# Centred output projections, a redone opening, and norm biases as separate products, in a four-layer cross-attention kernel

## What was changed

Seven norms (all but 2 and 6) no longer centre x by a product of its own. The output weights ahead of them are centred once, in the kernel: VectorE sums each weight column block (`centre_sum`) and subtracts the mean (`centre_sub`). The centred tile is opened by the centring matrix times `xb`, the old x with the projection's bias, and closed by the products of the centred weights. Where the residual itself is needed later (layer 1, layer 3), the uncentred projection is computed as well (`project`) and added by VectorE (`residual`).

The bias of a norm is copied along the positions by ScalarE (`lnb`). The first products of the stage behind it are then taken from `lnb` and from the scaled `xn`, both into one accumulation; y is still made for the later products, except in norms 7 and 8.

The opening has 11 fill products for 17, another order of its steps, and no fill between its scores. The order of PSUM tiles and the places of a few preparation steps, copies and fill products are changed to fit.

```diff
@@ -246,12 +249,12 @@
             return sem(f"tile_taken{TI[name] % 4}"), TI[name] // 4 + 1
-        LN_X = {0: "proj0", 1: "proj1", 2: "proj2", 3: "proj3", 4: "proj4", 5: "h3", 6: 5, 7: "proj5", 8: "proj6"}
+        LN_X = {2: "proj2", 6: 5}
         def x_ready(part):
             return gone(part) if isinstance(part, str) else at("y_ready", part, 1)
-        WARM_START = 17
+        WARM_START = 11
         WARM_C, WARM_V, WARM_Y, WARM_QR = 2, 2, 6, 4
         def warm(pe, bank, times):
...
@@ -284,10 +294,88 @@
             last.then_inc(sem("tile_full"), 1)
+        CENTRED = {0: (0, 4), 1: (0, 8), 3: (8, 1), 4: (0, 4), 5: (4, 4), 7: (8, 1), 8: (9, 4)}
+        CENTRE_IN_TAIL = {(0, 0): (0,), (0, 2): (1,), (1, 0): (7,), (1, 2): (8,)}
+        def centred(k, i):
+            first, _ = CENTRED[k]
+            return wo0[:, 128 * i:128 * i + 128] if k == 0 else W[0][:, 128 * (first + i):128 * (first + i) + 128]
+        def centred_all(k):
+            first, count = CENTRED[k]
+            ap = wo0[:, :] if k == 0 else W[0][:, 128 * first:128 * (first + count)]
+            return ap.rearrange("p (i e) -> p i e", e=128)
+        def out_weights(k):
...
+        def centre_sum(dve, k):
+            name = {0: "w0_in", 1: "w1s_in", 3: "w2_in", 4: "w2_in", 5: "w2_in", 7: "w3_in", 8: "w3_in"}[k]
+            dve.wait_ge(sem(name), 16)
+            dve.wait_ge(*at("w_centred", 0, list(CENTRED).index(k)))
+            dve.tensor_reduce(wmean[:, 0:CENTRED[k][1]], out_weights(k), AX.X, ALU.add).then_inc(sem("w_sum"), 1)
+            dve.wait_ge(*at("w_sum", 0, 1 + list(CENTRED).index(k)))
+            dve.tensor_scalar(wmean[:, 0:CENTRED[k][1]], wmean[:, 0:CENTRED[k][1]], -1.0 / D, None, ALU.mult).then_inc(sem("w_mean"), 1)
+        def centre_sub(dve, k):
+            count = CENTRED[k][1]
+            read_before = {3: "proj0", 4: "c1", 5: "c1", 7: "c3", 8: "c1"}
+            if k in read_before:
+                dve.wait_ge(*tile_full(read_before[k]))
+            dve.wait_ge(*at("w_mean", 0, 1 + list(CENTRED).index(k)))
+            dve.tensor_tensor(centred_all(k), out_weights(k), wmean[:, 0:count].unsqueeze(2).broadcast_to([128, count, 128]), ALU.add)\
+               .then_inc(sem("w_centred"), 1)
+        def xb_ready(k):
+            return {0: at("xb_ready", 0, 1), 1: gone("proj0"), 3: at("xb_ready", 0, 2), 4: at("xb_ready", 0, 3),
+                    5: at("xb_ready", 0, 4), 7: at("xb_ready", 0, 5), 8: gone("proj5")}[k]
+        def out1_weights(i):
+            return w1("s", "o", 128 * i, 128 * i + 128)
+        def ln_open(pe, k):
+            pe.wait_ge(*tile_free(f"c{k}"))
+            pe.wait_ge(*xb_ready(k))
+            pe.wait_ge(*centre_done(k))
+            pe.matmul(tile(f"c{k}"), center, xb[:, :], start=True, stop=False, skip_group_check=True)
+        def ln_terms(pe, k, rhs, lo, hi):
+            for i in range(lo, hi):
+                last = pe.matmul(tile(f"c{k}"), centred(k, i), rhs[:, i, :], start=False, stop=(i + 1 == CENTRED[k][1]),
+                                 skip_group_check=True)
+            if hi == CENTRED[k][1]:
+                last.then_inc(sem("tile_full"), 1)
+        def project(pe, name, weights, rhs, lo, hi, count):
+            if lo == 0:
+                pe.wait_ge(*tile_free(name))
+            for i in range(lo, hi):
+                last = pe.matmul(tile(name), weights(i), rhs[:, i, :], start=(i == 0), stop=(i + 1 == count), skip_group_check=True)
+            if hi == count:
+                last.then_inc(sem("tile_full"), 1)
         def ln_pe(pe, k, before=None, warm_v=WARM_V):
-            warm_tile(pe, f"c{k}", WARM_C)
-            pe.wait_ge(*x_ready(LN_X[k]))
-            dense(pe, f"c{k}", [(center, x[:, :])])
+            if k == 6:
+                pe.wait_ge(*tile_free("c6"))
+                pe.wait_ge(*lnb_ready(5))
+                pe.matmul(tile("c6"), center, lnb[:, :], start=True, stop=False, skip_group_check=True)
+                warm(pe, 4, 2)
+                pe.wait_ge(*xn_ready(5))
+                pe.matmul(tile("c6"), center, xn[:, :], start=False, stop=True, skip_group_check=True).then_inc(sem("tile_full"), 1)
+            elif k in LN_X:
+                warm_tile(pe, f"c{k}", WARM_C)
+                pe.wait_ge(*x_ready(LN_X[k]))
+                dense(pe, f"c{k}", [(center, x[:, :])])
             if before:
                 before(0)
...
@@ -296,9 +384,19 @@
             if before:
                 before(1)
+        LN_BIAS = {0: "l1b1", 1: "l1b2", 2: "l1b3", 3: "l2b", 4: "l2b", 5: "l2b", 6: "l3b1", 7: "l3b2", 8: "l3b3"}
+        def lnb_ready(k):
+            return at("lnb_ready", 0, k + 1)
+        def xn_ready(k):
+            return gone(f"c{k}")
         def ln_act(act, k):
             act.wait_ge(*tile_full(f"c{k}"))
             act.activation(sq[:, :], tile(f"c{k}"), ACT.Square).then_inc(sem("ln_sq"), 1)
...
@@ -306,13 +404,23 @@
         def ln_dve(dve, k, dst, g, b):
             dve.wait_ge(*at("ln_rec", k, 1))
+            if k == 6:
+                dve.wait_ge(*at("y_ready", 5, 1))
             dve.scalar_tensor_tensor(xn[:, :], tile(f"c{k}"), bcol(g), rstd[:, :], ALU.mult, ALU.mult).then_inc(*taken(f"c{k}"))
             dve.wait_ge(*gone(f"c{k}"))
-            dve.tensor_scalar(dst[:, :], xn[:, :], bcol(b), None, ALU.add).then_inc(sem("y_ready"), 1)
-        def add_to_x(dve, name, b):
+            if k < 7:
+                dve.tensor_scalar(dst[:, :], xn[:, :], bcol(b), None, ALU.add).then_inc(sem("y_ready"), 1)
+        def residual(dve, name, b, before):
             dve.wait_ge(*tile_full(name))
-            dve.scalar_tensor_tensor(x[:, :], tile(name), bcol(b), x[:, :], ALU.add, ALU.add).then_inc(*taken(name))
+            dve.wait_ge(*before)
+            dve.scalar_tensor_tensor(xb[:, :], tile(name), bcol(b), xb[:, :], ALU.add, ALU.add).then_inc(*taken(name))
+        def with_bias(act, b, before):
+            act.wait_ge(*before)
+            act.activation(xb[:, :], x[:, :], ACT.Identity, bias=bcol(b)).then_inc(sem("xb_ready"), 1)
         def prep_pe(pe, n, j):
...
@@ -429,7 +537,7 @@
                                      ALU.mult, ALU.add).then_inc(sem("rep_split"), 1)
-        START = [("k", 0), ("k", 1), ("k", 2), ("r", 3), ("k", 3), ("r", 4), ("r", 5), None, ("v", 0), ("v", 1), ("v", 2)]
+        START = [("k", 0), ("k", 1), ("k", 2), ("r", 3), ("k", 3), ("r", 4), ("r", 5), ("v", 0), None, None, ("v", 1), ("v", 2)]
         START_STEPS = [step for step in START if step]
...
@@ -494,6 +602,11 @@
             for bank, part in QUERIES:
                 pe.matmul(PS[:, bank, part], split_bias(f"qr{n}"), split_ind(part), start=True, stop=False,
                           skip_group_check=True)
+            pe.wait_ge(*lnb_ready(4 * n - 1))
+            pe.matmul(PS[:, 4, 0:S], wcol(n, "qr", 0), lnb[:, :], start=False, stop=False, skip_group_check=True)
+            for g in range(1, 4):
+                pe.matmul(PS[:, 3, S * g:S * (g + 1)], wcol(n, "qr", g), lnb[:, :], start=False, stop=False, skip_group_check=True)
+            pe.matmul(PS[:, 3, GQ:GQ + LEFT], wcol(n, "ql"), lnb[:, S - LEFT:S], start=False, stop=False, skip_group_check=True)
         def cross_q_pe(pe, n, src):
             pe.matmul(PS[:, 4, 0:S], wcol(n, "qr", 0), src[:, :], start=(n == 0), stop=True, skip_group_check=True)\
...
@@ -602,8 +715,6 @@
                               skip_group_check=True).then_inc(sem("left_moved"), 1)
                 if n and i not in VALUES and (i < 8 or i % 2 == 0) and i < END[0] + AHEAD:
                     warm(pe, 6, 1)
-                if n == 0 and len(START) <= i < END[0] + AHEAD:
-                    warm(pe, 6, 2)
                 if i + 1 - AHEAD in END[:3]:
                     nm_pe(pe, n, END.index(i + 1 - AHEAD))
...
@@ -621,13 +732,10 @@
             for k in range(4 * NT - BATCH, 4 * NT):
                 pv_pe(pe, n, k // NT, k % NT)
             sums_pe(pe, n, 2)
-            name = ("proj0", "proj4", "proj6")[n]
-            pe.wait_ge(*tile_free(name))
+            ln_open(pe, 4 * n)
             for p, (lo, hi) in enumerate(PIECES):
                 pe.wait_ge(*at("on8", n, p + 1))
-                for g in range(lo, hi):
-                    last = pe.matmul(tile(name), wcol(n, "co", g), O8[:, g, :], start=(g == 0), stop=(g == 3))
-            last.then_inc(sem("tile_full"), 1)
+                ln_terms(pe, 4 * n, O8, lo, hi)
...
@@ -703,6 +813,9 @@
                 if i + 1 in END:
                     negated_maxima(dve, n, END.index(i + 1))
             for p, (lo, hi) in enumerate(PIECES):
+                for k in CENTRE_IN_TAIL.get((n, p), ()):
+                    centre_sum(dve, k)
+                    centre_sub(dve, k)
                 part = piece_cols(p)
                 dve.wait_ge(*at("sums8", n, p + 1))
...
@@ -755,8 +868,14 @@
         def self_pe(pe, src):
             for name, b0 in (("q", 0), ("k", 2)):
                 for i in range(8):
```

(156 more changed lines are left out.)

36 lines of the change are left out of this document (27 added, 9 removed).

## What the kernel has to compute

```python
# x: (8, 100, 128), ctx: (8, 1444, 96), all float32; 16 heads in every attention
# layer 0: cross attention alone
x = attn(x @ Wq, ctx @ Wk, ctx @ Wv) @ Wo + bo
# layer 1: each norm ahead of its part (head size 64)
h = h + self_attn(ln1(h)) @ wo1 + bo1
h = h + cross_attn(ln2(h), ctx) @ wo2 + bo2
lin, gate = split(ln3(h) @ w_ff1 + b_ff1)
h = h + lin * gelu(gate) @ w_ff2 + b_ff2
# layer 2: each norm behind its part (head size 8), one shared gain and bias
x = ln(x + self_attn(x) @ w_so + b_so)
x = ln(x + cross_attn(x, y) @ w_co + b_co)
x = ln(x + relu(relu(x @ w1 + b1) @ w2 + b2) @ w3 + b3)
# layer 3: each norm ahead of its part (head size 8), causal and padding masks
x = x + self_attn(ln1(x)) @ proj_w + proj_b
x = x + cross_attn(ln2(x), enc) @ out_w + out_b
x = x + gelu(ln3(x) @ mlp1_w + mlp1_b) @ mlp2_w + mlp2_b
# ln(x) = (x - mean) * rsqrt(var + 1e-5) * gain + bias
```

## The kernel as it stood

| | |
|---|---|
| time, median of 3 runs | 328.7 us |
| time of the profiled execution | 328.83 us |
| span of its slowest core | 327.0 us |
| spans of the eight cores | 325.7 to 327.0 us |
| granted TensorE clock, mean of a core | 0.995 to 1.000 |
| busy: PE, DVE, ACT, POOL | 94%, 57%, 51%, 19% |
| the chain that ended last: PE, DVE, ACT | 78%, 15%, 5% |

### One profiled run, no edit

One profiled execution on the slowest core, in us unless ns is written; L12 is line 12 of the kernel. 1 busy time (PEld: TensorE's weight loads), 2 busy tenths in 40 slices (PEclk: granted clock), 3 DMA queues, 4 the chain that ended last, 5 costly groups with the idle time before them and its releaser, 6 DMA issues.

```text
span 327.0 us, 7493 instructions; the slowest of 8 cores (325.7 to 327.0 us)
## 1 busy us (share of the span) xinstructions
PE 306.4 (94%) x3040; PEld 247.7 (76%) x3040; DVE 188.0 (57%) x413; ACT 166.4 (51%) x415; POOL 62.8 (19%) x64
## 2 busy tenths in 40 slices
PE   8989999899997999999999889999989999899986
PEld 7658776779976888878787778677769878777675
DVE  3487773236297777876524438975342335887431
ACT  1355778325368676667416213677731122287733
POOL 9074754000300000000008903000100703000000
PEclk9999999999999999999999999999999999999999
DMA  7249960000740000000017960000000772000000
GB/s 145 85 102 270 284 222 2 2 0 2 228 144 0 2 0 1 2 0 1 2 28 234 179 144 1 1 2 3 7 1 2 129 158 57 0 2 3 3 2 6
DMA packets 4566, 20.08 MB, mean 61 GB/s; under 512 B 1877, under 2 KB 2153, under 8 KB 4020
## 3 DMA queue, kind: packets, MB, share of 16 engines
q1 hardware_dynamic: 3392, 18.32, 20.8%
q0 software_dynamic: 832, 1.14, 2.6%
q10 hardware_dynamic: 308, 0.14, 0.2%
HBM read 12.32 MB, written 0.05 MB: 38 GB/s over the span
## 4 chain that ended last, share of the span: by engine, by line
PE 78%; DVE 15%; ACT 5%; issue 2%; DVEq 0%; ACTq 0%
PE PS L566 8%; PE PS L556 8%; PE PS L1167 8%; PE PS L260 8%; DVE mx L696 7%; PE PS L531 6%; PE PS L1149 5%; PE PS L1134 5%; PE PS L269 3%; PE PS L1329 3%; PE PS L334 2%; PE PS L282 2%; DVE mx L1243 2%; PE PS L548 1%; PE PS L890 1%
## 5 line engine op out<-in xcount | busy, mean ns | idle before, releaser
L696 DVE TENSOR_REDUCE mx<-PS 128x1 f32<-128x482 f32 (+2 forms) x114 | 67.7, 644 | 15.2 <-PE PS L531 14.1
L663 ACT ACTIVATE PT<-PS 128x400 f32<-128x400 f32 x144 | 60.2, 514 | 10.3 <-PE PS L556 9.8
L556 PE MATMUL PS<-Qbd,Kcat 128*128 128x400 f32 x144 | 47.1, 376 | 1.6 <-ACT Qbd L655 0.8
L531 PE MATMUL PS<-Kcat,Qbd 128*128 128x482 f32 (+1 forms) x108 | 46.6, 437 | 0.5 <-issue 0.5
L260 PE MATMUL PS<-const 128*128 128x112 f32 x288 | 43.9, 278 | 0.6 <-ACT sK L962 0.6
L260 PEld LDWEIGHTS PS<-const 128*128 128x128 f32 x288 | 39.4, 192 | 2.7 <-issue 1.2
L556 PEld LDWEIGHTS PS<-Qbd,Kcat 128*128 128x128 f32 x144 | 24.8, 181 | 13.5 <-ACT PT L663 8.4
L1243 DVE TENSOR_REDUCE mx<-PS 128x1 f32<-128x482 f32 (+3 forms) x39 | 24.9, 655 | 10.6 <-PE PS L1149 10.6
L1254 DVE TENSOR_TENSOR Pl<-PS,Ph 128x512 fp32r<-128x512 f32 (+4 forms) x39 | 25.8, 663 | 6.5 <-ACT Ph L1210 6.3
L1204 ACT ACTIVATE P<-PS,shift 128x482 f32<-128x482 f32 (+1 forms) x36 | 23.7, 660 | 10.8 <-DVE shift L1250 10.7
L566 PE MATMUL PS<-PT,Vaug 128*32 128x100 f32 (+1 forms) x1152 | 29.1, 251 | 0.0
(11 more groups left out here) (233 smaller groups left out, 499.5 us busy)
## 6 DMA issues: line engine op xcount, KB each, us to landing
Kcat<-kh SPq DMA_DIRECT2D x22, 180.5 KB, 3.8
W<-in_w SPq DMA_DIRECT2D x1, 2944.0 KB, 12.3
wc<-in_w1c SPq DMA_DIRECT2D x1, 2688.0 KB, 19.3
ws<-in_w1s SPq DMA_DIRECT2D x1, 2048.0 KB, 11.7
Kcat<-kl SPq DMA_DIRECT2D x11, 180.5 KB, 3.9
W<-in_w SPq DMA_DIRECT2D x1, 1920.0 KB, 8.9
Kleft<-kh POOLq DMA_DIRECT2D x16, 45.1 KB, 4.2
W<-in_w SPq DMA_DIRECT2D x2, 320.0 KB, 8.1
```

Of the source, the lines that this page charges most:

```text
L531: last = pe.matmul(out, Qbd[:, t // 3, q0:q0 + 128], Kcat[:, t // 3, part], start=True, stop=True)
L556: pe.matmul(PS[0:TC[c], 4 + k % 3, 0:GQ], Kcat[:, g, TO[c]:TO[c] + TC[c]], Qbd[:, g, :], start=True, stop=True).then_inc(sem("st"), 1)
L663: act.activation(PT8[0:TC[c], k % RING, :], PS[0:TC[c], 4 + k % 3, 0:GQ], ACT.Exp, scale=S8)\
L696: dve.tensor_reduce(mx8[:, t, k:k + 1], PS[:, i % 3, 0:cols], AX.X, ALU.max)\
```

## Measured

New time over old: 0.983, so faster.

| | before | after |
|---|---|---|
| time, median | 328.70 us (328.43 to 328.86, 3 runs) | 322.57 us (322.14 to 324.76, 4 runs) |
| ratio, 95% interval | | 0.983 [0.981, 0.985] |
| span of the slowest core, profiled execution | 327.0 us (core 4) | 320.4 us (core 3) |
| spans of the eight cores | 325.7 to 327.0 us | 318.2 to 320.4 us |
| cores with a mean granted clock of 0.995, of eight | 2 | 5 |

What follows compares the result with a forecast made beforehand. No engine was taken as the limit where the change acts: norms are chains of short, waiting steps. Centring 6.2, bias 1.8, loss -1.2 and opening 2.0 sum to 8.8 us, so 320.0 us, range 316.8 to 324.3 us.

Steps and rivals of the forecast that it cites:

- Centring: In seven norms the last output product closes the centred tile itself, saving 0.88 us each: 6.2 us.
- the bias products: Behind nine norms the bias addition, 0.33 us each, leaves the path; 3.0 us possible, 1.8 us kept including the earlier gelu table.
- the opening: At the kernel's start twelve of 34 fill matmuls go and values spread around the leftover units: 2.0 us gained.
- the shorter fill: At the kernel's start fill matmuls ahead of the first query product go: at most 2.8 us, capped by the loads.
- the gelu's table: The earlier gelu table gives half a microsecond, counted within the 1.8 us for the bias.
- Norm 1: Three projection products and a residual addition stand ahead of the upper queries' copy and the key products: 1.2 us lost.
- moved key products: Key products moved to the norms occupy TensorE beside the bias tile's extra products, themselves about 0.9 us in most norms.
- strongest way to the other side: Less fill in opening and norms lowers the granted clock, doubling some 15 us of products: 335 us; slower by over 2%, 0.04.
- VectorE's column sums: The column sums and subtractions that make the centred weights fall into waits of VectorE; no cost was counted.

## Looking back

### Why the prediction held in its range and missed in its terms

It forecast 320.0 us, 8.8 us less, within 316.8 to 324.3, and gave 0.76 to more than 2% faster. Measured: 322.57 us, 6.1 us less by the medians, 1.7%. The direction was right and the time lies in the range, but the gain of over 2% that it thought likeliest did not come: the forecast gain was over a third too large. Centring and the bias products came as priced, the opening gave twice its term, and losses came that the sum did not have.

**The main cause of the measured gain is the opening.** It carries some 4 of the 6.1 us: with the old opening put back into the changed kernel it took 326.8 us, 4.2 us more, and its first exponential stood at 30.3 us, against 26.2 us with the new one and 30.4 us before. Centring by itself gave more, 6.2 us by the traces (no run took it out), but the stretches behind the opening gave back some 6 us, most of it through work that was moved to make room. The prediction had 2.0 us for the opening. It put the shorter fill at 2.8 us at most, capped by the loads, and counted it and the new order of the steps together at 2.0 us; the fill left out between the scores had no price. In the trace the shorter fill alone gives 2.0 us (first exponential at 28.2 us with 17 fill products and the new order), because the inputs were there when it ended: the first key product starts at 8.37, right behind it, where it had started at 10.51. The other 2.2 us come from the rest of the new opening: one block of values now fills TensorE's wait for the leftover keys (1.55 us idle before, 0.66 us after), and the products that nobody reads are gone from between the scores. No run shows these two apart. The step that failed is the size of this term: it left room for the shorter fill alone, and the rest of the opening was worth as much again.

**Centring was sized right, 0.88 us in each of seven norms.** The output product now closes the tile that the square reads. From its start to the square's is 0.50 us where it was 1.38 us, in norms 0, 3, 4, 7 and 8, and by 0.87 and 0.93 us less in norms 1 and 5, 6.2 us in all. What went is one isolated product, one addition and their hand-overs. The Trainium skill, "TensorE: Matmul & The Clock Gate", "Step-by-step: what each phase is for", says that a single isolated matmul cannot hide its drain, the way of its last column through the array, while a stream of them does. The trace agrees in kind: from the start of the lone centring product to the start of the square that reads it went 0.50 us (318.53 to 319.03), where a product in the stream of the second dense layer takes 0.24 us (sixteen in 3.81 us).

**The bias products and the gelu's table gave 1.7 to 1.9 us, as forecast (1.8 us).** The prediction had 1.3 us for the bias and half a microsecond for the table. With the bias products taken out and as much fill in their place the kernel took 324.0 us, and the norms' distances grew by 1.37 us in all. Why it is not 3.0 us was forecast: the scaled product is ready 0.33 us earlier, but TensorE is still at the extra products in norms 0, 1, 4 and 7. Norm 5 lost 0.06 us: fill products stood in the queue ahead of its own product. The half microsecond from the earlier gelu table did come (from the square of norm 2 to the gelu went 3.23 us for 3.84, of which 0.13 us is the bias), and was more than lost behind it.

**Norm 1 gave back 0.9 us, near the forecast 1.2 us.** From ScalarE's copy of the lower queries to the first maximum the changed kernel takes 4.89 us (81.18 to 86.07), against 4.00 us (87.28 to 91.28). Three projection products and a residual addition stand ahead of the upper queries' copy, and centring's 0.87 us there is just eaten.

**These losses were not in the sum at all**, 5.1 us together, and they are why the time did not reach 320 us:

- A key piece of layer 3 (one of the blocks in which that layer's keys are made ahead of time) ahead of the second relu of layer 2, 1.6 us. The change moved the product of this piece behind the second dense layer but left VectorE's half of it ahead of the relu, and TensorE's fill behind it. The relu began 5.44 us after the layer's first product instead of 3.85 us. With VectorE's order turned round it was 3.86 us again, and the stretch to layer 3's queries 1.3 us shorter on all eight cores. The prediction counted moved key products only as work beside the bias products, and had no cost for one that stands ahead of a relu.
- The second table load, 1.0 us of the 1.5 us that gelu to addition grew (2.84 to 4.31 us). A key piece put behind the gelu made ScalarE wait 1.00 us for its product before it loaded the table, 1.28 us, with a chain of copies behind. With the load right behind the gelu 0.95 us came back. The Trainium skill, "ScalarE: Activation LUTs", "What ACT_TABLE_LOAD costs", gives 1283 ns for the load and some 1380 ns of drain besides. The load agrees with the trace, 1.28 us; the drain does not, for the gelu's own load starts 0.02 us behind the copy ahead of it and the gelu 0.01 us behind the load, so here a switch costs 1.3 us in all, and the measurement decides.
- A lower clock in layer 1, 1.3 us. TensorE is idle for 2.0 us, until 94.61, while ScalarE makes exponentials; on five cores of eight the granted clock then goes to 0.50, the lower of its two levels (1.2 and 2.4 GHz), for some 3.4 us, and these five took 78.0 to 78.2 us for the stretch, the other three 76.9 us. Before, two cores did so, and they were the two that had come out of the opening first, so the slowest core did not pay. The wait is the same before and after (2.02 and 2.04 us). With it filled no core fell there and all took 76.9 to 77.1 us; but with the old opening back and the wait open only one of eight fell, so what decides whether a core falls stays open. The prediction named a fall of the clock as its strongest way to the other side, at 335 us, for thinner fill. It also took the clock as 1.0 throughout, where two cores had already fallen. A fall came, but behind a wait that the change did not touch, once on a core, and at a tenth of that price.
- VectorE's column sums for layer 2's weights in the last steps of layer 1, 0.3 us; the prediction had them in waits. The lead fell there from 3.91 to 3.65 us as three sums and three subtractions of 0.28 to 0.68 us came between the splits that TensorE waits for; this is read from the trace, and no run moved them.
- In the first maxima of layer 2's cross attention, 0.4 us. VectorE's cast of the negated maxima starts 0.54 us behind the start of the step ahead of it, where it started 0.19 us behind; nothing was tried on it, and its cause stays open.

**Sum.** Against the kernel before, opening, centring, bias and table give 4.3, 6.2, 1.2 and 0.5 us, 12.2 us in all. (The bias counts 1.2 us against the kernel before, 1.4 us against the one with fill in its place, where three norms took 0.06 us longer than before.) The losses are 0.9 (norm 1), 1.6, 1.5, 1.3, 0.3 and 0.4 us, 6.0 us in all. That leaves 6.2 us; the spans differ by 6.6 us, and the part behind the last norm is 0.2 us of the rest. That the forecast came within 3 us was luck in part: an opening worth 2.3 us more than forecast stood against 5 us of losses that it did not have.

**Why three mends did not show in the median.** In the key piece, the table load and the layer 1 wait the mended stretch is shorter by 0.95 to 1.3 us in the trace (for the wait on the cores that had fallen), and none of the three kernels is faster by its median (322.7, 323.1 and 325.1 us, for 322.6). The time is that of the slowest of eight cores. In the kernel before, the slowest core stays within 326.7 to 327.3 us in 14 more runs; in the changed kernel and these three it goes from 319.7 to 323.8 us, as single cores fall behind the others (below). A gain of 0.3% is under that. The mean span of the eight cores is steadier, and it shows two of the three: 319.8 us for the changed kernel, 318.6 us with the key piece mended and 318.8 us with the table load moved, each apart from it in every run. With the wait in layer 1 filled it is 319.8 us again, so that mend is not shown to pay.

### What to carry to other kernels

When independent work is moved to make room, follow it on every engine: the piece that left TensorE's queue at one place still stood ahead of a relu in VectorE's and ahead of a table load in ScalarE's, and the two cost 2.3 us by the runs that mended them, over a third of what centring won. Ask of each fill product whether its end or the arrival of the inputs starts the real work; here six of them cost 2.0 us. And where the time is that of the slowest of several cores, compare stage by stage in the traces and take the mean span of the cores beside the slowest: medians hid gains of 1 us that both showed.

### What the runs showed beside

In two of the 64 profiled cores, both with the new opening, TensorE stops for over a microsecond in the middle of a run of products, with no wait on another engine that the profile shows. A core of the kernel with the key piece mended, timeline and stretches:

```profile
43.03 0.88 PE L679 MATMUL PS<-PT,Vaug 128*32 128x100 f32 x28
...
46.11 0.71 PE L679 MATMUL PS<-PT,Vaug 128*32 128x100 f32 x20 [2.20 <-issue]
```

```profile
43.00:44.00 1.00, 0.91 (x29) 0.66 (x28) 1.00 (x2) 0.77 (x2) 0.00 (x0) 1.00 0.89 360
44.00:45.00 1.00, 0.00 (x0) 0.00 (x0) 0.01 (x1) 0.00 (x0) 0.00 (x0) 1.00 0.81 313
45.00:46.00 1.00, 0.00 (x0) 0.00 (x0) 0.00 (x0) 0.00 (x0) 0.00 (x0) 1.00 0.41 149
46.00:47.00 1.00, 0.89 (x21) 0.74 (x22) 0.00 (x0) 0.13 (x1) 0.00 (x0) 1.00 0.02 9
```

It stands for 2.20 us and goes on as the transfer of the weights, 313 GB/s at 44 us, runs out. In the kernel with the early table load another core stopped for 0.72 us at 36 us and for 1.41 us at the same place as here, and its clock then stood at 0.50 from 48 to 55 us: layer 0 took it 4.9 us longer. None of the 62 other cores has such a stop, those of the changed kernel and of the old opening among them, so two cases do not show that the new opening brings them. Of the runs without a trace, some of the changed kernel and of the three mended ones have a core 2 to 4 us behind most of the others; the eight with 17 fill products or without bias products have none. That the stop is a wait for instructions behind the weights' transfer fits the times, and was not tried.
